# Two normalised convolutions on eight cores: another queue for a small copy, twelve input slots, four output buffers

## The edit

`stack_side` moves from SyncE's program to ScalarE's: ScalarE issues the copy of part m + 2 in step m, after the wait for `lo_ready`, and SyncE keeps only that wait. The second part has twelve slots for units in place of eight; the four new ones lie in `mixed`, `sides`, `halves` and `halves_y`, which were output buffers and are free at the end of the first part. Units 8 to 11 are loaded as soon as these are free and the tiles they read are stored, unit u from 12 on when unit u - 12 is added. Four output buffers are left in place of eight: `both_weights` and the three tiles of `yst`.

```diff
@@ -72,7 +72,8 @@
 WIN, STEP = 16, 14
 NWIN = (H - WIN) // STEP + 1
 UNITS = -(-NWIN // 2)
-UN = 8
+EARLY_U = 8
+UN = 12
 Y1_GAP = 17
 
 FIRST_PIECES = ((slice(0, 1), slice(0, CB // 2)), (slice(0, 1), slice(CB // 2, CB)), (slice(1, 2), slice(0, CB)))
@@ -146,15 +147,14 @@
 
         UC = 2 * W
         JP = J_OUT + 2
-        yin = [xs[2 * (s // 4)][:, (s % 4) * UC:(s % 4 + 1) * UC] for s in range(UN)]
+        yin = [xs[2 * (s // 4)][:, (s % 4) * UC:(s % 4 + 1) * UC] for s in range(EARLY_U)]
+        yin += [mixed[:, 0:UC], sides[:, 0:2 * UC].bitcast(F32), halves[:, 4 * UC:6 * UC].bitcast(F32),
+                halves_y[:, 0:UC]]
         u_parts = [xs[1][:, s * 2 * CB * JP:(s + 1) * 2 * CB * JP].bitcast(F16)
                    .rearrange("p (w h c j) -> p w h c j", w=2, h=2, c=CB) for s in range(4)]
         u_nrm = [halves[:, s * 2 * UC:(s + 1) * 2 * UC].bitcast(F32) for s in range(2)]
-        yout = [mixed[:, 0:UC], halves[:, 4 * UC:6 * UC].bitcast(F32), sides[:, 0:2 * UC].bitcast(F32),
-                halves_y[:, 0:UC], both_weights[:, 0:2 * UC].bitcast(F32)]
-        FREE_OUT = len(yout)
-        yout += [yst[:, s * UC:(s + 1) * UC] for s in range(Y_TILES)]
-        NO = len(yout)
+        yout = [both_weights[:, 0:2 * UC].bitcast(F32)]
+        yout += [yst[:, n % Y_TILES * UC:(n % Y_TILES + 1) * UC] for n in range(CHUNKS - Y_TILES, CHUNKS)]
         NB1 = 3 * P
         b1f, pos = [xs[2][:, n * NB1:(n + 1) * NB1] for n in range(2)]
 
@@ -198,7 +198,7 @@
             sem("first_hi_ready"), sem("first_lo_ready"), sem("first_split_ready"))
         u_split_ready, u_conv_done = sem("u_split_ready"), sem("u_conv_done")
         added = [sem(f"added{s}") for s in range(UN)]
-        stored = [sem(f"stored{s}") for s in range(NO)]
+        stored = [sem(f"stored{s}") for s in range(4)]
 
         def part_rows(t):
             return t.rearrange("p (a j) -> p a j", j=J_IN)
@@ -245,9 +245,14 @@
 
         def unit_loaded(u):
 
-            if u < UN:
-                return first_loaded[u // (UN // 2)], 16 * C
-            return yin_loaded[u % UN], 32 * (u // UN - 1) + 16 * len(windows(u))
+            if u < EARLY_U:
+                return first_loaded[u // (EARLY_U // 2)], 16 * C
+            before = u // UN - (u % UN < EARLY_U)
+            return yin_loaded[u % UN], 32 * before + 16 * len(windows(u))
+
+        def rows_tile(u):
+
+            return CHUNKS - TILES + min(2 * STEP * u + STEP * (len(windows(u)) - 1) + WIN - 1, H - 1) // (RB * A_T)
 
         def unit_added(u):
 
@@ -255,8 +260,8 @@
 
         def unit_stored(u):
 
-            twice = (u % NO == 0) + (u == UNITS - 1)
-            return stored[u % NO], 16 * (u // NO + 1 + twice)
+            twice = (u % 4 == 0) + (u == UNITS - 1)
+            return stored[u % 4], 16 * (u // 4 + 1 + twice)
 
         block = ctx.enter_context(nc.Block())
 
@@ -276,13 +281,6 @@
 
             def load_edge(g):
                 sp.dma_start(edges[g % 2], edge[g]).then_inc(edge_loaded[g % 2], 16)
-
-            def stack_side(m):
-
-                r = m % RING
-                sp.wait_ge(lo_ready, m + 1)
-                sp.dma_start(side[r][P_HALF:P].rearrange("p (h e) -> p h e", h=2),
-                             both_halves[r][0:P_HALF, :, PS:]).then_inc(side_ready[r], 16)
 
             def store_tile(n):
 
@@ -297,15 +295,18 @@
 
             def load_channel(bank, c):
 
-                q = (c * (H + Y1_GAP) + UN * STEP * bank) * W
-                src = bass.AP(y1.tensor, y1.offset + q, [[W, WIN], [STEP * W, UN], [1, W]])
-                dst = xs[2 * bank][c::C, 0:UN // 2 * UC].rearrange("q (w e) -> q w e", w=UN)
+                q = (c * (H + Y1_GAP) + EARLY_U * STEP * bank) * W
+                src = bass.AP(y1.tensor, y1.offset + q, [[W, WIN], [STEP * W, EARLY_U], [1, W]])
+                dst = xs[2 * bank][c::C, 0:EARLY_U // 2 * UC].rearrange("q (w e) -> q w e", w=EARLY_U)
                 sp.dma_start(dst, src).then_inc(first_loaded[bank], 16)
 
             def load_unit(u):
 
                 s = u % UN
-                sp.wait_ge(*unit_added(u - UN))
+                if u >= UN:
+                    sp.wait_ge(*unit_added(u - UN))
+                if rows_tile(u) > rows_tile(u - 1):
+                    sp.wait_ge(*tile_stored(rows_tile(u)))
                 for w in windows(u):
                     q = STEP * (2 * u + w)
                     sp.dma_start(yin[s][:, w * W:(w + 1) * W],
@@ -335,7 +336,7 @@
                 if m % PARTS == UP and m >= PARTS:
                     store_tile(m // PARTS - 1)
                 if ahead < CHUNKS:
-                    stack_side(m + LEAD)
+                    sp.wait_ge(lo_ready, m + LEAD + 1)
                     if 0 <= m < LEAD:
                         load_piece(2, PIECES - LEAD + m)
                     if m == PARTS * SIGNS_CHUNK:
@@ -368,12 +369,16 @@
                         load_channel(bank, NCH - 1)
             store_tile(CHUNKS - 1)
 
-            for n in range(CHUNKS - Y_TILES, CHUNKS):
-                sp.wait_ge(*tile_stored(n))
-            for u in range(UN, UNITS):
+            sp.wait_ge(lo_ready, PARTS * (CHUNKS - 1) + DOWN + 1)
+            load_unit(EARLY_U)
+            sp.wait_ge(part_done, PARTS * CHUNKS)
+            load_unit(EARLY_U + 1)
+            load_unit(EARLY_U + 2)
+            sp.wait_ge(rows_ready, SUB * CHUNKS)
+            for u in range(EARLY_U + 3, UNITS):
                 load_unit(u)
-            for u in range(UNITS - NO, UNITS):
-                sp.wait_ge(*unit_stored(u))
+            for s in range(4):
+                sp.wait_ge(*unit_stored(UNITS - 4 + (s - UNITS) % 4))
 
         @block.gpsimd
         def _(pool):
@@ -565,6 +570,13 @@
                 nc.scalar.activation(junk, y_rows(n, i), ACT.Square, bias=unlevel[:, k:k + 1],
                                      accum_out=ysq[:, done:done + 1]).then_inc(squared, 1)
 
+            def stack_side(m):
+
+                r = m % RING
+                act.wait_ge(lo_ready, m + 1)
+                act.dma_start(side[r][P_HALF:P].rearrange("p (h e) -> p h e", h=2),
+                             both_halves[r][0:P_HALF, :, PS:]).then_inc(side_ready[r], 16)
+
             def high_weights(k):
                 act.wait_ge(wgain_ready, k + 1)
                 act.wait_ge(centre_added, k + 1)
@@ -584,6 +596,8 @@
                 if m % PARTS == MID:
                     centre(m // PARTS)
                 high_part(m)
+                if m >= 2:
+                    stack_side(m - 2)
             for n in range(CHUNKS):
                 k, t = divmod(n, TILES)
                 g, tile = divmod(n, GROUP_CHUNKS)
@@ -591,6 +605,8 @@
                     m = PARTS * n + part
                     if part == DOWN:
                         copy_half(n)
+                    if m + 2 < PARTS * CHUNKS:
+                        stack_side(m + 2)
                     if part == DOWN and tile == GROUP_CHUNKS - 2 and g + 1 < NG:
                         take_root(g + 1)
                     if m + LEAD < PARTS * CHUNKS:
@@ -647,7 +663,7 @@
             def store_unit(u):
 
                 act.wait_ge(*unit_added(u))
-                out, q = yout[u % NO], 2 * STEP * u + 1
+                out, q = yout[u % 4], 2 * STEP * u + 1
                 if u == 0:
                     act.dma_start(y2[0:WIN - 1, :, :].rearrange("r c e -> (r c) e"),
                                  out[0:P - C, 0:W]).then_inc(stored[0], 16)
@@ -655,13 +671,13 @@
                                  out[C:P - C, W:]).then_inc(stored[0], 16)
                 elif len(windows(u)) == 2:
                     act.dma_start(y2[q:q + 2 * STEP, :, :].rearrange("(w r) c e -> (r c) w e", w=2),
-                                 out[C:P - C, :].rearrange("p (w e) -> p w e", w=2)).then_inc(stored[u % NO], 16)
+                                 out[C:P - C, :].rearrange("p (w e) -> p w e", w=2)).then_inc(stored[u % 4], 16)
                 else:
                     for half in range(2):
                         cols = slice(half * W // 2, (half + 1) * W // 2)
                         act.wait_ge(added[u % UN], u // UN + 1 + half)
                         act.dma_start(y2[q:H, :, cols].rearrange("r c e -> (r c) e"),
-                                     out[C:P, cols]).then_inc(stored[u % NO], 16)
+                                     out[C:P, cols]).then_inc(stored[u % 4], 16)
 
             act.wait_ge(vr_ready, 1)
             nc.scalar.activation(rt[:], vr[:], ACT.Sqrt, scale=-1.0).then_inc(rt_ready, 1)
@@ -871,7 +887,7 @@
                 cols = slice(b0 * W // 2, b1 * W // 2)
                 bank = 4 * (u % 2)
                 nc.vector.scalar_tensor_tensor(
-                    out=yout[u % NO][:, cols], in0=acc[:, bank + b0:bank + b1, :].rearrange("p b e -> p (b e)"),
+                    out=yout[u % 4][:, cols], in0=acc[:, bank + b0:bank + b1, :].rearrange("p b e -> p (b e)"),
```

(9 more changed lines are left out.)

## The program it belongs to

```python
# x: 8 images, 8 channels, 1024 x 1024, float32
def _gn(v, G=4, eps=1e-5):          # groups of two channels
    g = v.reshape(B_, G, C_ // G, H_, W_)
    m = jnp.mean(g, axis=(2, 3, 4), keepdims=True)
    s = jnp.var(g, axis=(2, 3, 4), keepdims=True)
    return ((g - m) / jnp.sqrt(s + eps)).reshape(v.shape)

# _L0: 13 x 13 depthwise convolution, reflect padding
# _L1: 3 x 3 convolution over all 8 channels, edge padding, w = sign(w) * mean(|w|), bias
x = x + _L0_conv_ref(_gn(x), L0_conv_w)
x = x + _L1_conv_ref(_gn(x), L1_conv_weight, L1_conv_bias)
```

## The kernel as it stood

| what | before |
|---|---|
| time, median of 3 | 617.44 us (617.24 to 617.46) |
| the profiled execution's own time | 621.14 us |
| its span, slowest core (2) | 619.3 us |
| spans of the cores | 609.1 to 619.3 us |
| busy: TensorE, VectorE, ScalarE, GpSimd | 86%, 81%, 66%, 21% |
| mean DMA rate over the span | 256 GB/s |
| SyncE's queue, share of 16 engines | 75.6% |
| ScalarE's queue, share of 16 engines | 14.4% |
| load of one window (x<-y, 512 KB, two a unit) | 22.2 us to landing, median |
| store of a unit (896 KB) | 11.5 to 14.0 us to landing, medians by buffer |
| copy of side rows (130 KB) | 5.1 us to landing, median |
| the second part's first full convolution, last addition | 406.4 us, 612.2 us |
| a unit of the second part on TensorE, undisturbed | 5.3 us |
| issue of a store on ScalarE's queue | 0.32 us, during an activation |

### One profiled run, no edit

The page is one execution under the profiler, slowest core; times in us unless marked ns, Lnnn a source line. Parts: engine busy times, 40 slices in busy tenths (PEclk is TensorE's granted clock), DMA queues, the critical chain, the costliest instruction groups (busy, mean ns, idle before and its releaser), DMA issues.

```text
span 619.3 us, 7981 instructions; the slowest of 8 cores (609.1 to 619.3 us)
## 1 busy us (share of the span) xinstructions
PE 531.6 (86%) x2914; PEld 237.3 (38%) x2914; DVE 504.7 (81%) x583; ACT 410.4 (66%) x453; POOL 130.9 (21%) x69
## 2 busy tenths in 40 slices
PE   0009799999999999999999998599999789888895
PEld 0003234434443434434344333255555344444452
DVE  3789989889999799998799852698887677777794
ACT  0036847787877787877787854599766667666760
POOL 1035333333334333334342500000000000000000
PEclk9999989999999999999999999799999999999999
DMA  8985999999989999775569999939999999999986
GB/s 225 311 254 137 264 284 236 285 260 227 277 221 239 273 267 292 211 196 144 147 154 231 249 223 230 278 78 319 323 317 323 303 313 332 316 328 307 329 297 224
DMA packets 111595, 158.31 MB, mean 256 GB/s; under 512 B 5837, under 2 KB 84557, under 8 KB 111557
## 3 DMA queue, kind: packets, MB, share of 16 engines
q1 hardware_dynamic: 102624, 124.25, 75.6%
q10 hardware_dynamic: 8933, 33.56, 14.4%
HBM read 77.90 MB, written 67.11 MB: 234 GB/s over the span
## 4 chain that ended last, share of the span: by engine, by line
PE 51%; DMA 26%; DVE 10%; issue 4%; ACT 4%; SPq 3%; DVEq 0%; ACTq 0%
PE acc L423 33%; DMA x<-y 18%; PE acc L439 9%; PE acc L504 6%; DMA sides<-halves 5%; DMA x<-in_xb 3%; DVE halves L784 3%; SPq L267 2%; DVE xbn L705 2%; ACT halves L618 2%; PE acc L499 1%; PE acc L494 1%; ACT x L623 1%; DVE yst L797 1%; ACT x L630 1%
## 5 line engine op out<-in xcount | busy, mean ns | idle before, releaser
L423 PE MATMUL acc<-halves,both_weights 128*128 128x512 f16 x1152 | 264.2, 386 | 9.6 <-DVE both_weights L777 7.2
L504 PE MATMUL acc<-x,sign 128*128 128x512 f16 x584 | 177.0, 385 | 18.7 <-ACT x L644 15.6
L423 PEld LDWEIGHTS acc<-halves,both_weights 128*128 128x128 f16 x1152 | 109.5, 99 | 159.5 <-issue 30.0
L856 DVE TENSOR_TENSOR x<-halves,x 128x2048 f16<-128x2048 f32 (+2 forms) x39 | 84.0, 2155 | 36.4 <-ACT x L623 36.1
L784 DVE SCALAR_TENSOR_TENSOR halves<-x,gain,halves 128x1040 f16<-128x1040 f32 x64 | 94.4, 1476 | 17.0 <-ACT halves L548 16.9
L618 ACT ACTIVATE halves<-x,shift_n,gain_y 128x2048 f32<-128x2048 f32 (+1 forms) x35 | 72.4, 2067 | 46.7 <-DMA x<-y 46.2
L797 DVE SCALAR_TENSOR_TENSOR yst<-acc,unscale,halves_y 128x1024 f32<-128x1024 f32 x64 | 81.7, 1277 | 17.7 <-PE acc L441 11.1
L391 POOL TENSOR_TENSOR mixed<-x 128x1040 f32<-128x1040 f32 x32 | 64.6, 2019 | 140.8 <-DVE halves L784 130.4
L705 DVE BATCH_NORM_STATS2 xbn<-x 128x6 f32<-128x508 f32 (+1 forms) x128 | 79.2, 667 | 16.0 <-DMA x<-in_xb 15.7
L556 ACT ACTIVATE halves_y<-acc,level,unscale 128x1024 f32<-128x1024 f32 x32 | 38.5, 1204 | 72.5 <-PE acc L423 37.9
L565 ACT ACTIVATE square_buf<-yst,unlevel 128x1024 f16<-128x1024 f32 x64 | 72.7, 1136 | 18.1 <-DVE yst L797 18.1
(11 more groups left out here) (87 smaller groups left out, 379.8 us busy)
## 6 DMA issues: line engine op xcount, KB each, us to landing
x<-y SPq DMA_DIRECT2D x73, 512.0 KB, 22.2
y<-yst SPq DMA_DIRECT2D x32, 1024.0 KB, 7.5
x<-in_xb SPq DMA_DIRECT2D x56, 520.0 KB, 7.2
sides<-halves SPq DMA_DIRECT2D x96, 130.0 KB, 5.1
y<-yst ACTq DMA_DIRECT2D x12, 896.0 KB, 11.8
x<-in_xb SPq DMA_DIRECT2D x8, 585.0 KB, 7.2
y<-halves ACTq DMA_DIRECT2D x5, 896.0 KB, 12.6
y<-sides ACTq DMA_DIRECT2D x5, 896.0 KB, 14.0
```

The costliest lines, as they stand in the source:

```text
L423: mm = nc.tensor.matmul(sums(part)[:, a:a + 4, :], wt[k % 2][:, w:w + P], part_rows(src[r])[:, a:a + 4, j:j + J_OUT], start=starts and j = ...
L504: mm = nc.tensor.matmul(out, wt, src[:, c0 + tap - 1:c1 + tap - 1, 1:1 + J_OUT], start=first, stop=last)
L856: nc.vector.tensor_tensor(dst[:, ws, 1, cs, 1:1 + J_OUT], src, dst[:, ws, 0, cs, 1:1 + J_OUT], ALU.subtract).then_inc(ready, 1)
```

## On the chip

The kernel now needs 1.3% less time.

The changed kernel takes 608.86 us (median of 6, 607.72 to 610.98) against 617.34 us; the ratio is 0.9869, 95% interval 0.9851 to 0.9886. So it is 8.5 us faster by the medians, 8.1 by the ratio, where I had forecast 15.9.

The account below looks back on a forecast made before the run. TensorE was taken to pace the first stage, DMA transfers to set the second's end. 617.4 - 12 (early loads) - 5 (side rows) + 1 (output buffers) = 601.4 us; predicted 601.5, between 595 and 610, faster 0.92.

Parts of the forecast that it names:

- The term of the second part: Second stage, 425 to 600 us: loading units 8 to 11 early takes 13 us of transfers off it; 12 us gain taken.
- the one on the side rows: First stage, 60 to 378 us: side-row copies moved to ScalarE's queue save 5 of TensorE's 9.2 us of waits.
- The queue of its own: First stage: on ScalarE's own queue the side-row copies pass the large transfers they stood behind; part of the 5 us.
- ScalarE's load: First stage: 96 issues, 58 us, mostly hide; if not, 19 us lateness, with late stores 622 us; slower given 0.05.
- Four output buffers: Buffer wanted again after about 21 us, store lands some 13 us after issue: tight, 1 us of loss taken.

## Looking back

### Why the prediction was right in direction and too large in size

**What made the kernel faster.** The four units that are loaded right after the first part, while the queues had room (DMA share 0.61 from 398 to 425 us on the slowest core). With those loads held back until unit 0 was added, and all else of the change kept, the kernel took 619.1 us instead of 608.9. With the small copies of side rows put back on SyncE and the second part's changes kept, it took 609.25 us, 7.5 us less than before by the ratio, of 8.1 for the whole change. The mechanism is the one forecast: between 398 and 425 us the rate rose from 169 to 267 GB/s, and TensorE's idle time in the saturated stretch from 425 to 600 us fell from 15.0 to 5.5 us.

**The term of the second part was too large: I took 12 us, less 1 us for the buffers; the second part's changes measured 7.5 us with the copies on SyncE.** The forecast was that the four units, 4.2 MB, would fit into the stretch from 398 to 425 us, because at 320 GB/s it could carry 4.1 MB more. It could not: with the loads there the DMA share was 1.04, so the engines were full, and the rate was 267 GB/s. The slowest core sent 2.6 MB more in it and the mean core 1.9 MB, which at 318 GB/s is 8 and 6 us (an estimate), not 13. I had also read the gap on the core where it was widest, 169 GB/s of 169 to 247. A smaller share of the miss is that the metric takes the core that gains least: with the copies on SyncE the span of the median core, on the mean over the timed runs, fell by 9.0 us (611.4 to 602.4) and that of the slowest by 7.4 (615.1 to 607.7).

The size depends on where the copies stand. With the copies two steps ahead on ScalarE in both kernels, the second part's changes gain 10.7 us (ratios 1.0043 and 0.9869), close to the 11 of the forecast; with the copies three steps ahead 7.0 us (0.9941 and 0.9827). The 10.7 are no proof of the 12: they hold some of the copies' lateness, which costs less in the changed kernel.

**The step that failed is the one on the side rows: I took 5 us of gain from the move to ScalarE's own queue.** The move alone measured 2.7 us of loss (619.2 us, ratio 1.0043), and beside the other changes it gained 0.6 us, within the intervals. I had read 9.2 us of waits for copies on the core that waited longest (5.9 on the mean) and put them down to the place in SyncE's queue. I had not looked at when they fell nor at when the copies would be issued. Between 100 and 300 us no core waited at all before; after the whole change the cores waited 3.0 us there on the mean, after the move alone 2.8. The copies now were issued two parts ahead instead of four, and behind an activation that waits for TensorE. Issued one step earlier, ahead of that wait, the same move gained: 613.3 us instead of 619.2 in the old kernel (6 us), 606.5 instead of 608.9 in the changed one. So the step was wrong for the place where the issue was put. With the place mended the gain over copies on SyncE was 3.6 us in the old kernel and 3.1 in the changed one. That is near the 5, but in part by luck: the waits for side rows fell by 1.6 us only in the old kernel, from 5.9 to 4.3 on the mean of the cores, and the copies hardly landed sooner.

**The queue of its own.** I had said that on it the copies pass the large transfers. Between 100 and 300 us they did not land sooner: their median time to landing was 5.1 to 6.3 us on the eight cores of three kernels with the copies on ScalarE, and 3.7 to 6.4 us in two with the copies on SyncE. Between 350 and 392 us, where SyncE's queue is fullest, the mean of the cores' medians was 7.3 us in the changed kernel against 8.4 before, 7.5 and 7.8 in the old kernel with the copies moved, and 8.3 with them back on SyncE. The Trainium skill, "DMA: Bandwidth & Descriptors", section "Issuing engines are not separate DMA queues", says that DMAs issued from ScalarE, SyncE or GpSimd run on the same 16 DMA engines and interleave, and that issuing on several only saves the time the sequencer takes to start them. The trace agrees with that for most of the first part; at its end the copies landed 0.5 to 1.1 us sooner, and what made them do so was not shown.

**ScalarE's load.** I had feared that 96 issues of 0.6 us would make ScalarE late. Its busy time from 60 to 378 us did not change (238.7 us in both), and with the issue in the better place the kernel was faster than with the copies on SyncE. The place in its program was the cost, not the issues.

**Four output buffers.** I took 1 us for them. The waits are there, 8 to 27 us a core on VectorE, and the chain that ended last runs through stores. Yet a fifth buffer took away all of them and not the time (609.8 us, ratio 0.9881 against 0.9869): on the slowest core the waits turned into waits for loads. The median core seems to have gained 2.9 us (603.4 to 600.5 us, means of six and four timed runs). Below some 2 us the cost to the kernel's time stays open.

**What stays open.** By the ratios the move alone costs 2.7 us and the second part's changes alone gain 7.5, which would make 4.8; the whole gained 8.1, and the intervals leave 1 to 5 us for the difference. The likely reason is that part of the copies' lateness is hidden in the changed kernel. Three kernels have the same second part: with the copies three steps ahead on ScalarE, on SyncE, and two steps ahead on ScalarE the first part ended at 387.5, 391.2 and 395.7 us, and the second part took 208.9, 206.6 and 205.1 us (medians of the cores, one profile each). The sooner the first part ends, the longer the second takes; in the old kernel it took the same, 215.1 and 214.9 us, after a first part of 392.1 and 388.0. With profiles good to some 4 us this is a sign and no proof. Nor was it settled why three steps ahead on ScalarE beat four on SyncE in the old kernel. The shorter waits for side rows account for 1.6 of the 3.6 us. Over the timed runs the median core gained 2.2 us and the slowest 3.8, as the cores of a run lay closer together (5.6 us from fastest to slowest, before 8.9); why they did is open.

### What to carry to other kernels

Where a stretch is held by the DMA engines, look for the idle time just ahead of it and for buffers that are already free: a transfer moved there is worth its bytes over the saturated rate. Count how many bytes the idle stretch really takes: here the engines were full in it at 267 GB/s, not at the 318 to 320 of the stretch behind it. Read the result on the slowest core: one buffer more there only changed what was waited for, though the median core seems to have gained from it. When a small copy moves to another engine's queue, first find in that engine's program the waits that now stand before it; one step was worth 6 us in the old kernel and 2.6 in the changed one, more than the queue.

### What the runs showed of the hardware that was not expected

Full DMA engines carried different rates: a share of 1.04 was 267 GB/s between 398 and 425 us, where the loads had been moved to, and 0.98 was 318 GB/s between 425 and 600 us. An idle share turned into bytes at the second rate is too large for the first stretch.

A queue of its own hardly changed how soon a copy of 130 KB landed beside 1 MB transfers: 5.5 to 6.3 us at the median in the changed kernel against 3.7 to 6.4 before in the middle of the first part, 5.8 to 8.0 against 7.9 to 9.2 at its end.

With the same program on all cores, and each with its own data, the second part differed by 9.5 us between cores (201.1 to 210.6 us, with the copies on SyncE) once the queues were full from its first microseconds, where it had been 4.5 us before. The difference goes by pairs of cores. In each of the four timed runs with the fifth buffer one core of every pair (0 and 1, 2 and 3, 4 and 5, 6 and 7) was 6.2 to 11.5 us longer than the other, 8.9 us on the mean, where cores of different pairs differed by 5.9; it was not always the same one of the two. So the two cores of a pair seem not to run independently of each other here; what they share was not measured.

And the total of waits for one kind of transfer said little on its cost: VectorE's 175 us for stores, summed over the cores, vanished with a fifth buffer while the time stayed at 609 to 610 us.
